# A vision tower on one core: the value-spreading DMAs of the second attention issued from ScalarE's queue instead of SyncE's

## Chip, cores and metric

The kernel runs on one core of a Trainium2 chip. The metric is device time in microseconds of one execution, on chip; lower is better.

## The reference

64 images of 96 x 96 pixels are cut into 36 patches each, so there are 2304 tokens of 192 channels, and 12 heads of 16 channels. Everything is float32.

```python
h = einsum('bld,hd->blh', patches(x), W) + b                      # patch embedding, 768 -> 192
# block 1: layernorm, attention without a softmax
q, k, v = split(n @ Wqkv.T + bqkv)                                # n = layernorm(h)
q, k = rope(rmsnorm(q, g)), rope(rmsnorm(k, g))
h = h + (square(q @ k.T / 16) * causal) @ v @ Wo.T
# block 2: layernorm, router over 8 LoRA experts (top 2), softmax attention
w = top2(softmax(n @ Wg.T + bg))                                  # n = layernorm(h)
q, k, v = split(n @ Wqkv2.T + bqkv2 + 2 * lora(n, w))
h = h + softmax(q @ k.T / 4) @ v @ Wproj.T + bproj
```

## The kernel before

The tokens are handled in two units at once. A *tile* is 128 tokens (18 tiles); projections, layernorms, router and output work by tiles. A *group* is three images, the last two groups two images (22 groups); both attentions work by groups. A tile ends in the middle of an image in most cases, so it touches four or five images.

The kernel is a hand-written software pipeline. Each engine has its own instruction stream, made of a function `step(n)` called for n = 0, 1, 2 and so on; in a step stand a fixed list of operations, each for the tile or group that is a fixed number of steps behind (`front` is for tiles of block 1, `back` for tiles of block 2, `group` for groups). The engines wait for each other by semaphores only, so a step of an engine has no fixed length, and everything in one engine's stream runs in the written order. A step of ScalarE numbered n stands beside step n + 12 of TensorE.

**How values get to the attention.** For one image, three heads by 36 keys are stacked on 108 partitions, so that one matmul serves three heads. The values must therefore lie in a buffer `v1x` (or `v2x`) of 108 partitions in which each head's 36 rows hold only that head's columns. ScalarE copies the projected values from PSUM to `v1` (L663) or `v2` (L723), and then small DMAs from SBUF to SBUF *spread* them: for each image that a tile touches and each of three head rows, one DMA of up to 36 partitions x 64 numbers. That is 12 or 15 DMAs a tile and 80 x 3 = 240 for each attention. Line L302 issues those of the first attention, L314 those of the second, both from SyncE's queue, called SPq in the profile. The same queue carries the input tiles (L286) and the output stores (L319). The order in SyncE's step is: load, spread of values 1, store, spread of values 2.

**Who waits for what.** TensorE's `values1` (L448) waits for `v1_spread`, and `values2` (L602) for `v2_spread`. There are four buffers of each of `v1x` and `v2x`. `values1` of a group follows the projection of its last tile by one step; `values2` uses values whose spreads stand two or more steps earlier.

**ScalarE's step** is, in order: router exp, copy q2, square qk, copy v2 (L723), copy z1, copy scores 2 (L754), copy cat (L715), copy k1 (L684), copy q1 (L673), copy qk2 (L727), copy nmT (L759), copy x2T, copy k2, squares, probs, copy xnT, copy v1 (L663).

**TensorE's step** begins with the projection of q and k of the second attention (L510, L511, L513), then `values2` (L596, L602), the patch embedding of a tile (`tokens`, L369, 12 matmuls), and `turn_nm`, a transpose at L355 (all transposes have this line). PSUM bank 2 is shared by the projected q and k, the projected values and this transpose, and so `turn_nm` waits until ScalarE has copied q and k out:

```python
        ps_qk2 = banks[2][:, 0:2 * D]
        ps_v2 = banks[2][:, 0:D]
        ps_nmT = banks[2]

            def turn_nm(g):
                after(qk2_copied, backs(g + 3))
                after(v2_copied, backs(g + 2))
                after(nmT_copied, groups(g - 1))
                pe.wait_ge(low_set, g + 1)
```

After it come the transposes of x2 and qk2, `scores1` (L432), `shift` (L580), the gate, the projections of the first attention, `values1`, `scores2` (L551), the transposes of cat, `output1` (L463) and the transposes of s2.

Of the kernel before, what the change touches and what calls it, by code (L numbers as in the profile page):

```python
# [5 lines left out]
def vit_tower(nc, x_tiles, w_tok, b_tok, w_qkv1, w_o1, g_rows, rope_rows, causal_keep, head_rows,  # L6
# [17 lines left out]
    S = causal_keep.shape[1]  # L24
    IMAGES = TILES * P // S
    CH = 2
    HH = H // (2 * CH)
    C = D // CH
    PB = P // 2
# [12 lines left out]
    NV = 4  # L42
    NW = 4
# [4 lines left out]
    GROUPS = [(3 * i, 3) for i in range(IMAGES // 3 - 1)] + [(IMAGES - 4, 2), (IMAGES - 2, 2)]  # L48
# [6 lines left out]
    def group_of(token):  # L55

        return sum(1 for first, _ in GROUPS if first * S <= token) - 1
# [16 lines left out]
    def front(n, op):  # L74
        if n in FRONT_STEP:
            op(FRONT_STEP.index(n))

    def back(n, op):
        if n in BACK_STEP:
            op(BACK_STEP.index(n))  # L80

    def group(n, op):
        if 0 <= n < NG:
            op(n)
# [7 lines left out]
    def images_of(t):  # L92

        found = []
        for m in range(P * t // S, (P * t + P - 1) // S + 1):
            first, last = max(m * S, P * t), min((m + 1) * S, P * t + P)
            found.append((m, first - m * S, first - P * t, last - first))
        return found
# [3 lines left out]
    for g in range(NG):  # L102
        parts = sum(1 for t in range(TILES) for m, _, _, _ in images_of(t) if group_of(m * S) == g)
        SPREAD.append(16 * HH * parts + (SPREAD[g - NV] if g >= NV else 0))

    with ExitStack() as ctx:
# [3 lines left out]
        def sbs(name, shape, dtype=fp32, n=NB):  # L110
            return [sb(f"{name}_{i}", shape, dtype) for i in range(n)]

        def sem(name):
            return ctx.enter_context(nc.semaphore(name))
# [65 lines left out]
        v2 = sbs("v2", [P, HH, PB], n=NW)  # L180
        v2x = sbs("v2x", [KEYS, 3, HH * PB], n=NV)
# [46 lines left out]
        zeros_set = sem("zeros_set")  # L228
# [21 lines left out]
        t2_done, v2_done, v2_copied = sem("t2_done"), sem("v2_done"), sem("v2_copied")  # L250
        v2_spread = [sem(f"v2_spread{i}") for i in range(NV)]
# [4 lines left out]
        prob_set, z2_done, rden_set, z2_set = sem("prob_set"), sem("z2_done"), sem("rden_set"), sem("z2_set")  # L256
# [3 lines left out]
        ZEROS = 2 * NV + 1  # L260
        PADS = NB + len({6, 6})

        def loads(t):

            return 16 * (t // NB + 1)
# [15 lines left out]
        @block.sync  # L281
        def _(sp):
            def load(t):
                if t >= NB:
                    sp.wait_ge(tok_done, t - NB + 1)
                sp.dma_start(x_sb[t % NB][:, :, :], x_tiles[t]).then_inc(x_in[t % NB], 16)  # L286

            def load_next(t):

                if t + NB < TILES:  # L290
                    load(t + NB)

            def spread1(t):
                if t == 0:
                    sp.wait_ge(zeros_set, ZEROS)
                sp.wait_ge(v1_copied, t + 1)
                for m, j, row, count in images_of(t):
                    g = group_of(m * S)
                    if g >= NV:
                        sp.wait_ge(z1_done, g - NV + 1)  # L300
                    for h in range(HH):
                        sp.dma_start(v1x[g % NV][h * S + j:h * S + j + count, m - GROUPS[g][0], h * PB:(h + 1) * PB],  # L302
                                     v1[t % NW][row:row + count, h, :]).then_inc(v1_spread[g % NV], 16)

            def spread2(t):
                if t == 0:
                    sp.wait_ge(zeros_set, ZEROS)
                sp.wait_ge(v2_copied, t + 1)
                for m, j, row, count in images_of(t):
                    g = group_of(m * S)  # L310
                    if g >= NV:
                        sp.wait_ge(z2_done, g - NV + 1)
                    for h in range(HH):
                        sp.dma_start(v2x[g % NV][h * S + j:h * S + j + count, m - GROUPS[g][0], h * PB:(h + 1) * PB],  # L314
                                     v2[t % NW][row:row + count, h, :]).then_inc(v2_spread[g % NV], 16)

            def store(t):
                sp.wait_ge(out_set, t + 1)
                sp.dma_start(out[t], out_sb[t % NB][:, :]).then_inc(out_stored[t % NB], 16)  # L319

            for i in range(CK // 2):
                c = slice(2 * i, 2 * i + 2)
                sp.dma_start(tok_w[:, c, :], w_tok[:, c]).then_inc(tok_in[i], 16)
            sp.dma_start(qkv1_w0[:, :], w_qkv1[0:P]).then_inc(qkv1_in, 16)
            sp.dma_start(qkv1_w1[:, :], w_qkv1[P:D + 1]).then_inc(qkv1_in, 16)
            load(1)
            sp.dma_start(hmask[:, :], head_rows).then_inc(hmask_in, 16)
            sp.dma_start(o1_w[:, :, :], w_o1).then_inc(o1_in, 16)
            sp.dma_start(gate_w0[:, :], w_gate[0:P]).then_inc(gate_in, 16)
            sp.dma_start(gate_w1[:, :], w_gate[P:D + 1]).then_inc(gate_in, 16)  # L330
            load(2)
            sp.dma_start(qkv2_w0[:, :], w_qkv2[0:P]).then_inc(qkv2_in, 16)
            sp.dma_start(qkv2_w1[:, :], w_qkv2[P:D + 1 + E]).then_inc(qkv2_in, 16)
            sp.dma_start(lora_sb[:, :], w_lora).then_inc(qkv2_in, 16)
            sp.dma_start(shift_in[:, :, :], shift_heads).then_inc(shift_in_set, 16)
            sp.dma_start(sum_w[:, :], sum_heads).then_inc(last_in, 16)
            sp.dma_start(o2_w[:, :, :], w_o2).then_inc(last_in, 16)
            sp.dma_start(proj_b[:, :], b_proj.broadcast_to([P, D])).then_inc(last_in, 16)

            def step(n):  # L340
                front(n, load_next)
                front(n - 2, spread1)
                back(n - 9, store)
                back(n - 5, spread2)

            for n in range(NG + 9):
                step(n)
            for i in range(NB):
                sp.wait_ge(out_stored[i], loads(TILES - NB + (i - TILES) % NB))
# [295 lines left out]
        def _(act):  # L645
# [71 lines left out]
            def copy_v2(t):  # L717
# [4 lines left out]
                        act.wait_ge(v2_spread[g % NV], SPREAD[g])  # L722
                copy(v2[t % NW][:, :, :].rearrange("t h e -> t (h e)"), ps_v2).then_inc(v2_copied, 1)  # L723

            def copy_qk2(t):
                act.wait_ge(qk2_done, t + 1)
                copy(qk2[t % NB][:, :], ps_qk2).then_inc(qk2_copied, 1)  # L727
# [39 lines left out]
            def step(n):  # L767
                back(n - 14, router_exp)
                back(n - 15, copy_q2)
                front(n - 11, square_qk)  # L770
                back(n - 15, copy_v2)
                group(n - 13, copy_z1)
                group(n - 17, copy_s2)
                back(n - 14, copy_cat)
                front(n - 12, copy_k1)
                front(n - 12, copy_q1)
                back(n - 14, copy_qk2)
                group(n - 17, copy_nmT)
                back(n - 13, copy_x2T)
                back(n - 14, copy_k2)  # L780
                group(n - 12, squares)
                group(n - 17, probs)
                front(n - 10, copy_xnT)
                front(n - 11, copy_v1)
# [12 lines left out]
            for n in range(NG + 17):  # L797
                step(n)
# [381 lines left out]
```

## Time and profile before

| | us |
|---|---|
| three runs | 425.77, 429.74, 432.39 |
| their median | 429.74 |
| the profiled execution, its own time | 429.19 |
| its span, first to last instruction | 427.4 |
| mean granted clock of TensorE | 0.891 of full |

The span leaves out 1.8 us of the execution. The profile lists for each engine its busy time and what ended its idle time; issuing a DMA isn't counted as busy, and stands on a queue of its own, SPq for SyncE and ACTq for ScalarE. "PEclk" is TensorE's granted clock: 1.00 is 2.4 GHz and 0.50 is 1.2 GHz.

### The profile page before, as it was taken

What the parts mean: (1) busy time and instruction counts of PE and PEld (TensorE: products, weight loads), DVE (VectorE), ACT (ScalarE), POOL (GpSimd) and SP (SyncE); (2) the same over time, 40 slices, a digit from 0 to 9 for tenths busy, and PEclk for the clock granted to TensorE, in tenths of its full rate; (3) what the DMA queues carried; (4) which work ended last, traced back from release to release, by engine and by line L of the source; (5) the groups of instructions that cost most, each with busy time, mean ns of one, the idle gap of its engine ahead of it and who ended that gap; (6) DMA issues with size and microseconds to landing.
All of it is one profiled execution on the core that took longest, in us unless ns stands there. A gap on an engine that the chain in (4) does not pass through costs nothing.

```text
span 427.4 us, 8442 instructions
## 1 busy us (share of the span) xinstructions
PE 358.8 (84%) x2866; PEld 305.8 (72%) x2866; DVE 221.8 (52%) x702; ACT 137.1 (32%) x396; POOL 136.3 (32%) x108
## 2 busy tenths in 40 slices
PE   4689789999967686899999777999995990999875
PEld 3477657988757575798898666888884880987654
DVE  1267455547633736356575292666661760545633
ACT  1023245443431224233344222345352250213310
POOL 0568256425511523231354060544420510110000
PEclk9999899999996969599999896999996897569955
DMA  7711110010110101001021010000000000001000
GB/s 224 233 48 47 46 47 12 13 46 10 48 47 12 45 20 48 21 19 46 20 55 49 12 47 21 11 21 19 9 21 10 18 13 10 21 18 28 20 17 18
DMA packets 27742, 15.93 MB, mean 37 GB/s; under 512 B 20843, under 2 KB 25004, under 8 KB 27702
## 3 DMA queue, kind: packets, MB, share of 16 engines
q1 hardware_dynamic: 26574, 14.66, 13.2%
q10 hardware_dynamic: 1128, 0.74, 0.8%
q8 instruction: 25, 0.41, 0.4%
q14 instruction: 15, 0.12, 0.1%
HBM read 10.06 MB, written 1.77 MB: 28 GB/s over the span
## 4 chain that ended last, share of the span: by engine, by line
PE 41%; SPq 40%; POOL 4%; issue 4%; DMA 4%; DVE 2%; ACT 1%; ACTq 0%
SPq L302 21%; SPq L314 18%; PE bank L551 6%; PE bank L355 6%; PE bank L448 5%; DMA v1x<-v 4%; PE bank L369 4%; PE bank L602 3%; PE bank L463 3%; POOL rms L1054 2%; PE bank L596 2%; PE bank L615 2%; PE bank L510 2%; PE bank L511 2%; PE bank L513 2%
## 5 line engine op out<-in xcount | busy, mean ns | idle before, releaser
L1054 POOL TENSOR_TENSOR rms<-ms,minus_half 128x24 f32<-128x24 f32 x18 | 76.6, 4258 | 3.8 <-DVE ms L828 3.8
L448 PE MATMUL bank<-pat,v1x 108*48 108x36 f32 x512 | 27.6, 266 | 44.9 <-DMA v1x<-v 43.0
L448 PEld LDWEIGHTS bank<-pat,v1x 108*48 108x48 f32 x512 | 25.3, 185 | 55.7 <-issue 55.7
L887 DVE TENSOR_TENSOR h<-bank,h 128x192 f32<-128x192 f32 x18 | 6.4, 357 | 102.8 <-PE bank L463 102.8
L1049 POOL TENSOR_TENSOR rstd<-var,minus_half 128x1 f32<-128x1 f32 x18 | 9.8, 546 | 154.2 <-DVE var L899 154.2
L369 PE MATMUL bank<-tok_w,x_sb 128*128 128x192 f32 x216 | 45.0, 363 | 7.1 <-DMA tok_w<-in_w_tok 5.9
L369 PEld LDWEIGHTS bank<-tok_w,x_sb 128*128 128x128 f32 x216 | 39.7, 212 | 9.9 <-DMA x_sb<-in_x_tiles 4.1
L1062 POOL TENSOR_TENSOR pat<-pat,keep 108x432 f32<-108x432 f32 (+1 forms) x22 | 24.9, 1134 | 51.7 <-ACT pat L690 51.7
L972 DVE RECIPROCAL rden<-bank 128x216 f32<-128x216 f32 (+1 forms) x22 | 32.2, 1464 | 17.2 <-PE bank L602 17.2
L551 PE MATMUL bank<-q,k 96*108 96x72 f32 x256 | 37.6, 311 | 2.0 <-DVE k L868 1.2
L551 PEld LDWEIGHTS bank<-q,k 96*108 96x108 f32 x256 | 34.1, 220 | 3.5 <-ACT prob L764 1.4
L432 PE MATMUL bank<-q,k 96*108 96x72 f32 x256 | 28.1, 260 | 0.2 <-DVE k L868 0.2
L602 PEld LDWEIGHTS bank<-prob,v2x 108*48 108x48 f32 x512 | 26.8, 184 | 1.5
L432 PEld LDWEIGHTS bank<-q,k 96*108 96x108 f32 x256 | 27.0, 178 | 0.9 <-issue 0.8
L701 ACT COPY z1T<-bank 128x216 f32<-128x216 f32 (+5 forms) x24 | 7.4, 319 | 62.0 <-PE bank L448 62.0
L602 PE MATMUL bank<-prob,v2x 108*48 108x36 f32 x512 | 25.6, 256 | 0.0
L868 DVE TENSOR_TENSOR k<-k2T,hmask 96x324 f32<-96x324 f32 (+2 forms) x48 | 24.4, 551 | 0.6 <-ACT k2T L748 0.6
L759 ACT CAST nmT<-bank 24x108 fp32r<-24x108 f32 (+1 forms) x22 | 5.2, 235 | 55.4 <-PE bank L355 55.4
L754 ACT COPY s<-bank 108x432 f32<-108x432 f32 (+1 forms) x22 | 11.2, 507 | 32.5 <-PE bank L551 32.5
L463 PE MATMUL bank<-o_w,z1T 128*128 128x192 f32 x72 | 21.1, 431 | 0.5 <-ACT z1T L701 0.5
L1071 POOL TENSOR_TENSOR h1b<-h,proj_b 128x192 f32<-128x192 f32 x18 | 11.2, 621 | 29.8 <-DVE out_sb L991 29.8
L955 DVE TENSOR_REDUCE nm<-bank 108x12 f32<-108x432 f32 (+1 forms) x22 | 13.2, 601 | 13.5 <-PE bank L355 13.5
(109 smaller groups left out, 736.8 us busy)
## 6 DMA issues: line engine op xcount, KB each, us to landing
x_sb<-in_x_tiles SPq DMA_DIRECT2D x17, 384.0 KB, 3.5
v1x<-v SPq DMA_DIRECT2D x144, 9.0 KB
v2x<-v SPq DMA_DIRECT2D x144, 9.0 KB
out_h<-out_sb SPq DMA_DIRECT2D x18, 96.0 KB, 1.8
tok_w<-in_w_tok SPq DMA_DIRECT2D x3, 192.0 KB, 3.6
qkv_w<-in_w_qkv SPq DMA_DIRECT2D x2, 288.0 KB
x_sb<-in_x_tiles ACTq DMA_DIRECT2D x3, 128.0 KB, 3.2
o_w<-in_w_o SPq DMA_DIRECT2D x2, 192.0 KB, 8.6
```

The lines of the kernel that those rows point to most:

```text
L302: sp.dma_start(v1x[g % NV][h * S + j:h * S + j + count, m - GROUPS[g][0], h * PB:(h + 1) * PB], v1[t % NW][row:row + count, h, :]).then_in ...
L314: sp.dma_start(v2x[g % NV][h * S + j:h * S + j + count, m - GROUPS[g][0], h * PB:(h + 1) * PB], v2[t % NW][row:row + count, h, :]).then_in ...
L355: return nc.tensor.transpose(dst, src, ident[0:n, 0:n])
L369: mm = nc.tensor.matmul(ps_tok, x_sb[t % NB][:, c, :], tok_w[:, c, :], start=(c == 0), stop=(c == CK - 1))
L432: mm = nc.tensor.matmul(dst[:, c, :, i * S:(i + 1) * S], k1[g % NB][:, c, i, :], q1[:, c, :, at:at + S], start=True, stop=True)
L448: mm = nc.tensor.matmul(ps_z1[half * PB:half * PB + HH * DH, (c * n + i) * S:(c * n + i + 1) * S], v1x[g % NV][:, i, cp::CP], pat[g % NB][ ...
L463: mm = nc.tensor.matmul(ps_y1, z1T[:, c, at:at + P], o1_w[:, c, :], start=(c == 0), stop=(c == CH - 1))
L551: mm = nc.tensor.matmul(dst[:, c, :, i * S:(i + 1) * S], k2[g % NB][:, c, i, :], q2[:, c, :, at:at + S], start=(c == 0 and i == 0), stop=F ...
L602: mm = nc.tensor.matmul(ps_z2[half * PB:half * PB + HH * DH, (c * n + i) * S:(c * n + i + 1) * S], v2x[g % NV][:, i, cp::CP], prob[g % NB] ...
L972: nc.vector.reciprocal(rden[g % NB][:, :, 0:n], pairs(ps_z2[:, CH * n:2 * CH * n])).then_inc(rden_set, 1)
L1054: nc.gpsimd.tensor_tensor(rms[t % NB][:, :], ms[t % NB][:, :], minus_half[:, :], ALU.pow)\
L1062: nc.gpsimd.tensor_tensor(rows, rows, keep[:, :].unsqueeze(1).broadcast_to([KEYS, CP * GROUPS[g][1], S]), ALU.mult).then_inc(pat_set, 1)
```

## The change

The function `spread2` is moved from SyncE's stream to ScalarE's. The 240 DMAs, their sources, destinations and semaphores are the same. On ScalarE they stand behind the copy of cat and ahead of the copies of k1, q1 and qk2, in each step that has a `back` tile at n - 15: 18 steps of 12 or 15 DMAs.

```diff
@@ block.sync
-            def spread2(t):
-                if t == 0:
-                    sp.wait_ge(zeros_set, ZEROS)
-                sp.wait_ge(v2_copied, t + 1)
-                for m, j, row, count in images_of(t):
-                    g = group_of(m * S)
-                    if g >= NV:
-                        sp.wait_ge(z2_done, g - NV + 1)
-                    for h in range(HH):
-                        sp.dma_start(v2x[g % NV][...], v2[t % NW][row:row + count, h, :]).then_inc(v2_spread[g % NV], 16)
...
                 back(n - 9, store)
-                back(n - 5, spread2)
@@ block.scalar
+            def spread2(t):
+                if t == 0:
+                    act.wait_ge(zeros_set, ZEROS)
+                act.wait_ge(v2_copied, t + 1)
+                for m, j, row, count in images_of(t):
+                    g = group_of(m * S)
+                    if g >= NV:
+                        act.wait_ge(z2_done, g - NV + 1)
+                    for h in range(HH):
+                        act.dma_start(v2x[g % NV][...], v2[t % NW][row:row + count, h, :]).then_inc(v2_spread[g % NV], 16)
...
                 group(n - 17, copy_s2)
                 back(n - 14, copy_cat)
+                back(n - 15, spread2)
                 front(n - 12, copy_k1)
                 front(n - 12, copy_q1)
                 back(n - 14, copy_qk2)
```

On ScalarE, one step in the middle of the program reads as follows before (s is the copied second scores, q here q1, and the number behind a name is its buffer):

```order
L754 COPY s_2<-bank 108x432
L715 COPY catT<-bank 128x256
L684 COPY k1T<-bank 96x2x128
L673 ACTIVATE q<-bank,hmask 96x2x128 x2
L727 COPY qk_0<-bank 128x384
L759 CAST nmT<-bank 24x108
L706 COPY x2T<-bank 128x256
L748 COPY k2T<-bank 96x2x128
```

The same step in the changed kernel, whose line numbers are shifted:

```order
L753 COPY s_2<-bank 108x432
L702 COPY catT<-bank 128x256
L721 DMA v2x<-v_1 8x64 x3
L721 DMA v2x<-v_1 36x64 x9
L721 DMA v2x<-v_1 12x64 x3
L671 COPY k1T<-bank 96x2x128
L660 ACTIVATE q<-bank,hmask 96x2x128 x2
L726 COPY qk_0<-bank 128x384
L758 CAST nmT<-bank 24x108
L693 COPY x2T<-bank 128x256
L747 COPY k2T<-bank 96x2x128
```

The 15 DMAs of one tile now stand between the copy of cat and the copies of k1, q1 and qk; nothing else on ScalarE has moved.

On SyncE, a stretch in the middle of the program before:

```order
L319 DMA out_h<-out_sb 128x192
L314 DMA v2x<-v_2 24x64 x3
L314 DMA v2x<-v_2 36x64 x6
L314 DMA v2x<-v_2 32x64 x3
L286 DMA x_sb<-in_x_tiles 128x768
L319 DMA out_h<-out_sb 128x192
L314 DMA v2x<-v_3 4x64 x3
L314 DMA v2x<-v_3 36x64 x9
L314 DMA v2x<-v_3 16x64 x3
L286 DMA x_sb<-in_x_tiles 128x768
L302 DMA v1x<-v_3 32x64 x3
```

The same stretch in the changed kernel:

```order
L307 DMA out_h<-out_sb 128x192
L286 DMA x_sb<-in_x_tiles 128x768
L307 DMA out_h<-out_sb 128x192
L286 DMA x_sb<-in_x_tiles 128x768
L302 DMA v1x<-v_3 32x64 x3
L302 DMA v1x<-v_3 36x64 x6
L302 DMA v1x<-v_3 24x64 x3
```

Only the input tiles, the stores and the spreads of the first attention are left on SyncE; those of the second are gone from between them. The streams of TensorE, VectorE and GpSimd are the same in both kernels.

## Rows read from the trace of the kernel before

**Rows 1.** Page, busy time of each engine, share of the span, instructions.

```profile
PE 358.8 (84%) x2866; PEld 305.8 (72%) x2866; DVE 221.8 (52%) x702; ACT 137.1 (32%) x396; POOL 136.3 (32%) x108
```

**Rows 2.** Page, the chain that ended last, by engine and by line.

```profile
PE 41%; SPq 40%; POOL 4%; issue 4%; DMA 4%; DVE 2%; ACT 1%; ACTq 0%
SPq L302 21%; SPq L314 18%; PE bank L551 6%; PE bank L355 6%; PE bank L448 5%; DMA v1x<-v 4%; PE bank L369 4%; PE bank L602 3%; PE bank L463 3%; POOL rms L1054 2%; PE bank L596 2%; PE bank L615 2%; PE bank L510 2%; PE bank L511 2%; PE bank 
```

**Rows 3.** Waits of all engines: us in total, times, longest.

```profile
PE bank L448 <- DMA v1x<-v: 43.0, 10, 10.1
```

**Rows 4.** Lines L302 and L314: min/median/max ns, first and last start.

```profile
L302 SPq DMA_DIRECT2D v1x<-v x240: 518/714/2117, 26.3 to 365.7; - x120
...
L314 SPq DMA_DIRECT2D v2x<-v x240: 518/714/1409, 79.2 to 409.8; - x120
```

**Rows 5.** Timeline of SP's queue, 180 to 220 us: start us, us, what.

```profile
186.04 11.16 SPq L314 DMA_DIRECT2D v2x<-v  x15
...
210.26 8.90 SPq L314 DMA_DIRECT2D v2x<-v  x12
```

**Rows 6.** Timeline of ScalarE, 209 to 226 us.

```profile
209.35 0.38 ACT L715 COPY catT<-bank 128x256 f32<-128x256 f32 x1
212.15 0.48 ACT L727 COPY qk<-bank 128x384 f32<-128x384 f32 x1 [2.41 <-PE bank L513]
...
219.46 0.32 ACT L663 COPY v<-bank 128x192 f32<-128x192 f32 x1 [0.28 <-PE bank L407]
...
224.64 0.38 ACT L715 COPY catT<-bank 128x256 f32<-128x256 f32 x1
224.90 0.38 ACT L684 COPY k1T<-bank 96x256 f32<-96x256 f32 x1
225.16 0.84 ACT L673 ACTIVATE q<-bank,hmask 96x256 f32<-96x256 f32 x2
```

**Rows 7.** Timeline of TensorE, 195 to 250 us.

```profile
213.57 2.22 PE L369 MATMUL bank<-tok_w,x_sb 128*128 128x192 f32 x12
215.63 0.26 PE L355 MATMUL bank<-ident,nm 108*24 108x108 f32 x1
```

**Rows 8.** Timeline of the start of the program, 0 to 8 us.

```profile
0.73 1.36 ACTq L788 DMA_DIRECT2D x_sb<-in_x_tiles  x3
...
0.74 1.38 SPq L323 DMA_DIRECT2D tok_w<-in_w_tok  x3
...
4.05 1.90 ACTq L793 DMA_DIRECT2D keep<-in_causal_keep  x1
...
5.99 1.28 ACT L795 ACT_TABLE_LOAD   x1 [5.99 <-issue]
```

**Rows 9.** Timeline of TensorE, two of its waits for values.

```profile
45.47 1.28 PE L448 MATMUL bank<-pat,v1x 108*48 108x36 f32 x24 [2.64 <-DMA v1x<-v]
...
259.03 1.30 PE L448 MATMUL bank<-pat,v1x 108*48 108x36 f32 x24 [4.89 <-DMA v1x<-v]
```

**Rows 10.** Chain in order of time, 191 to 195 and 260 to 266 us: start, us.

```profile
191.90 1.29 PE bank L551 x12
...
193.41 0.65 PE bank L463 x4
194.06 0.81 PE bank L355 x8
...
260.34 2.37 PE bank L551 x12
...
263.13 1.28 PE bank L463 x4
264.41 1.56 PE bank L355 x8
```

**Rows 11.** Windows: stretch, us, then busy (x) of PE, PEld, DVE, ACT, POOL; PEclk; DMA; GB/s.

```profile
253.00:259.00 6.00, 1.14 (x4) 0.38 (x2) 2.76 (x11) 0.59 (x3) 0.59 (x1) 1.00 0.06 10
259.00:261.00 2.00, 1.97 (x28) 1.93 (x29) 0.00 (x0) 0.40 (x2) 0.00 (x0) 0.50 0.08 14
```

More of the change, by code:

```diff
@@ L303, in spread1 @@
                                      v1[t % NW][row:row + count, h, :]).then_inc(v1_spread[g % NV], 16)
-            def spread2(t):
-                if t == 0:
-                    sp.wait_ge(zeros_set, ZEROS)
-                sp.wait_ge(v2_copied, t + 1)
-                for m, j, row, count in images_of(t):
-                    g = group_of(m * S)
-                    if g >= NV:
-                        sp.wait_ge(z2_done, g - NV + 1)
-                    for h in range(HH):
-                        sp.dma_start(v2x[g % NV][h * S + j:h * S + j + count, m - GROUPS[g][0], h * PB:(h + 1) * PB],
-                                     v2[t % NW][row:row + count, h, :]).then_inc(v2_spread[g % NV], 16)
             def store(t):
@@ L723, in copy_v2 @@
                 copy(v2[t % NW][:, :, :].rearrange("t h e -> t (h e)"), ps_v2).then_inc(v2_copied, 1)
+            def spread2(t):
[7 more added lines that the diff above has]
+                    for h in range(HH):
+                        act.dma_start(v2x[g % NV][h * S + j:h * S + j + count, m - GROUPS[g][0], h * PB:(h + 1) * PB],
+                                     v2[t % NW][row:row + count, h, :]).then_inc(v2_spread[g % NV], 16)
             def copy_qk2(t):
```

## The prediction

> **What bounds the kernel now.** I read the chain that ended last first, because the busy table misleads here: TensorE is busy 84% of the span and ScalarE 32% [rows 1], and SyncE does not appear, since issuing isn't counted. The chain gives 41% to TensorE and 40% to SyncE's queue, 21% at L302 (values 1) and 18% at L314 (values 2) [rows 2]. So the second question is what that queue does all the time. Its two lines hold 240 DMAs each, at a median of 714 ns, the first at 26.3 us, the last at 409.8 us [rows 4]. A burst of 15 takes 11.16 us and one of 12 takes 8.90 us [rows 5], that is 0.74 us for each DMA with the gap behind it, and 480 x 0.74 = 355 us in 384. The queue is full. A tile costs it two bursts, about 20 us, while an undisturbed step takes 15.3 us, from one copy of cat at 209.35 us to the next at 224.64 us [rows 6]. The third view, the waits, shows what this costs: L448 waits 43.0 us in ten waits for the values of the first attention [rows 3], which stand in the same queue. `values2` doesn't appear as a waiter for its values; it has steps to spare. Last I looked at the clock. Behind a wait of 4.89 us [rows 9] TensorE's granted clock is 0.50, after 1.00 in the wait itself [rows 11].
>
> So there are two costs in the kernel now that a free SyncE would take away: the waits, and the half clock behind them. L551, L463 and eight transposes took 1.29 + 0.65 + 0.81 = 2.75 us in an undisturbed step, and 2.37 + 1.28 + 1.56 = 5.21 us behind the wait, so 2.5 us are lost each time [rows 10]. Eight of the ten waits are of 2.6 us or more (the first of them is 2.64 us [rows 9]), the other two under a microsecond. An estimate of the kernel with no such wait is 427.4 - 43.0 - 8 x 2.5 = 364 us of span.
>
> **What is taken from SyncE.** 240 issues, 178 us of its queue. What is left there is 240 spreads and the loads and stores: some 11 us a tile, against steps of 15 us and more. L448 needs the values one step after they are copied, with a burst of 9 to 12 us and a landing; that fits from now on. I take the 43 us of waits and the 20 us behind them as gone: -63 us. Loads of input tiles and stores come earlier and are on no path.
>
> **What is added on ScalarE.** By its busy share ScalarE has room: 137 us of work and 178 us of issues are 315 us in 427. But it runs in order, and the question is who waits for the instruction behind the burst. First the price of an issue there. At the start both queues issue side by side: three loads in 1.36 us on ScalarE's queue and three in 1.38 us on SyncE's, 0.45 us each [rows 8]. So an issue costs the same on either. The nearest row for the spread itself is the median of 714 ns of the same DMAs [rows 4], and I take the bursts as they are, 8.90 and 11.16 us, 10.0 us in the mean over the 18 tiles (240 x 0.75 / 18). The bounds are 0.45 us for each from the loads, and 1.90 us, which one issue on ScalarE's queue took [rows 8]. The latter stood alone, and I don't carry it over 240. And does ScalarE compute while its queue issues? Its first table load starts at 5.99 us, with the idle time before it put down to issue, and the last issue before it ran from 4.05 us for 1.90 us, to 5.95 us [rows 8]. It waited for its own issues. So a burst is a hole in ScalarE.
>
> Now the place of the hole. Take the end of the copy of cat, 209.35 + 0.38 = 209.73 us [rows 6], as zero. Before, the copy of qk ran at 212.15 us, as soon as its matmul was done [rows 6], and TensorE went on without a pause: its 12 patch matmuls from 213.57 us, then the transpose of nm at 215.63 us [rows 7], +5.9 us. That transpose may not start before the copy of qk has ended, as both use bank 2. With the burst ahead of it, the copy of qk ends at +0.05 (the gap to the first issue) + 10.0 (burst) + 1.1 (copies of k1 and q1, from 224.90 to 226.00 us) + 0.48 (its own) [rows 6], and TensorE answers 0.06 us later: +11.7 us. It stands still from +5.9 to +11.7: 5.8 us in a mean step, 4.7 us behind 12 DMAs and 6.9 us behind 15. Nothing later in TensorE's stream can be drawn forward, since all of it stands behind this transpose; k1, q1, nmT and x2T, which the next matmuls need, come from behind the burst as well. VectorE is delayed too (its split of k1 waits for the copy of k1), by about as much, so it adds little.
>
> Over 18 bursts this is 18 x 5.8 = 104 us. In seven of these steps TensorE has no patch matmuls to cover with (2.1 us each, +15 us), and in six ScalarE has no k1 and q1 to copy (-1.1 us each, -7 us): 112 us.
>
> **The clock behind the new stalls.** They are as long as the waits that go, and those were followed by the half clock. I price them alike, 2.5 us each, at 16 of 18 places (at the last two the clock is low now already): +40 us.
>
> **The sum.** 427.4 - 43.0 - 20 + 112 + 40 = 516 us of span, and with the 1.8 us outside it 518 us. The profiled execution (429.19 us) is 0.5 us under the median of the three runs, so nothing is shifted for that. What the change does is to swap ten waits for 18 longer ones, and a queue with nothing to compute for an engine with sixteen copies a step.
>
> **Where the Trainium skill speaks.** The rows say that issuing is the dearest thing in this kernel: 480 issues of 0.71 us in one queue [rows 4]. The Trainium skill (DMA: Bandwidth & Descriptors, Issuing engines are not separate DMA queues) says that starting DMAs from several engines saves only the sequencer's time to start them, usually small against the transfer. Here that time is the large part, so the page would allow the gain of the first rival below. The same skill (Perfetto Trace Analysis, DMA Instruction — HWDGE) says that the block which makes the descriptors is locked for one instruction at a time and shared by the two sequencers. That speaks against this change even more than my sum, and is the third rival below.
>
> **Rivals.**
> *ScalarE's idle time hides the bursts.* It is 68% idle [rows 1], and if its queue issued beside its copies, or if TensorE had other work at that place, only the gain would be left: 364 + 1.8 = 366 us, faster by 15%. It decides if the copy of k1 can start within some 3 us of the copy of cat. Against it stand the table load that waited for the issues, and bank 2. Chance 0.08.
> *An issue of a spread on ScalarE costs 0.45 us*, as the loads did. A mean burst is then 6.0 us, the stall 6.0 + 1.7 - 5.9 = 1.8 us, 18 times 32 us, and with the +8 us of the special steps 40 us; half of the stalls would be long enough for the clock, 20 us: 364 + 40 + 20 + 1.8 = 426 us, no change. But the same DMAs cost 0.71 us on a queue that costs the same for loads. Chance 0.06.
> *The two queues hold each other up.* The spreads of the first attention start at the copy of v1, at 219.46 + 0.32 us, 4.2 us behind the transpose of nm, and run for 10 us; the next copy of cat ends 9.4 us behind it, at 225.02 us [rows 6, 7]. So 4.8 us of SyncE's burst fall on ScalarE's. If only one can issue at a time, ScalarE's burst grows by 4.8 us at some 15 tiles: 72 us more, 590 us. For it: at 4 us in the program single issues of both queues were long (one of 1.90 us [rows 8]). Against it: the loads ran side by side at 0.45 us. Chance 0.14.
> *The forecast*, with the clock at half behind most stalls or (478 us) behind none: 0.72.
>
> **How the numbers follow.** The time is that of the forecast, 518 us. The low end is the forecast without any clock loss and a little shorter bursts, 470 us; the high end, 595 us, just takes in the price of the third rival. Outside lie the hidden case, the cheap issue and what may go beyond the third rival, together under 0.2. Faster by over 2% holds the first rival and a little of the second, 0.09; within 2%, about what a measurement of this kernel can tell from no change, is the rest of the second, 0.04; slower 0.87.
>
> **What would show it.** In the profile after: ScalarE's queue with 240 DMAs at about 0.71 us; the wait of L448 for its values gone; on TensorE a new idle time of 4 to 7 us, some 18 times, in front of the transpose behind L369, ended by ScalarE's copy of qk or of k1; SyncE's queue half empty; the share of ScalarE's queue in the chain near 35%; a mean clock under 0.89. The forecast is wrong if ScalarE's copies run between its own issues, if an issue there is far from 0.71 us, if L302's DMAs are longer while ScalarE issues, or if TensorE's clock stays at 1.00 behind the stalls.

## The result, and the profile after

The changed kernel takes 546.32 us (median of 4 runs, 537.84 to 550.88) against 429.52 us (4 runs). The ratio is 1.264, with a 95% interval of 1.239 to 1.290. Ratios and their intervals, here and below, are taken from the fast runs alone (within 1.5% of the quickest of the same kernel) and medians from all runs, so a ratio can differ a little from the quotient of two medians. The profiled execution, the quickest of the four, took 537.84 us with a span of 536.0 us and a mean granted clock of 0.785 (before 0.891).

The page of the changed kernel: the busy time, the granted clock in 40 slices, and the chain that ended last, by engine and by line.

```profile
PE 404.2 (75%) x2866; PEld 347.7 (65%) x2866; DVE 219.9 (41%) x702; ACT 137.4 (26%) x396; POOL 135.2 (25%) x108
...
PEclk9697996858969699597786969959767585778755
...
PE 57%; ACTq 24%; ACT 4%; POOL 3%; issue 3%; SPq 3%; DVE 2%; DMA 0%
ACTq L721 24%; PE bank L342 8%; PE bank L419 6%; PE bank L538 6%; PE bank L435 5%; PE bank L602 4%; PE bank L589 3%; SPq L302 3%; PE bank L567 3%; PE bank L379 2%; PE bank L450 2%; PE bank L380 2%; PE bank L523 2%; PE bank L583 2%; POOL rms
```

SyncE's queue had 40% of the chain [rows 2] and has 3%; ScalarE's queue, which had nothing, has 24% at L721, the moved issues, where the prediction expected near 35%. TensorE is busy for 404 us where it was for 359 us [rows 1], with the same matmuls: a first sign that they ran at a lower clock.

The waits of the changed kernel: us in total, times, longest.

```profile
ACT k1T L671 <- issue: 119.2, 12, 11.6
DVE k L868 <- ACT k1T L671: 92.6, 13, 10.6
PE bank L342 <- ACT qk L726: 81.8, 14, 8.4
...
PE bank L567 <- ACT nmT L758: 12.0, 4, 6.6
...
PE bank L419 <- DVE k L868: 11.4, 3, 5.7
...
PE bank L435 <- DMA v1x<-v: 3.2, 2, 2.6
```

The wait of L448 for its values (43.0 us in ten [rows 3]) is down to 3.2 us; the line is L435 now. In its place TensorE waits 81.8 us in 14 waits at L342 for the copy of qk, 12.0 us for nmT and 11.4 us for VectorE's split of k1: 105.2 us, all of it behind bursts. The first of these lines says that the copy of k1 stood behind issues for 119.2 us in twelve steps.

What an issue costs on either queue, min/median/max ns:

```profile
L302 SPq DMA_DIRECT2D v1x<-v x240: 547/714/1842, 27.3 to 438.5; - x120
...
L721 ACTq DMA_DIRECT2D v2x<-v x240: 542/729/1497, 72.3 to 510.3; - x120
```

A burst in the timeline (start us, us, what):

```profile
275.61 0.52 ACT L753 COPY s<-bank 108x432 f32<-108x432 f32 x1 [0.94 <-PE bank L538]
...
275.89 0.77 ACTq L721 DMA_DIRECT2D v2x<-v  x1
276.02 0.38 ACT L702 COPY catT<-bank 128x256 f32<-128x256 f32 x1
...
276.69 8.39 ACTq L721 DMA_DIRECT2D v2x<-v  x11
...
280.25 2.22 PE L356 MATMUL bank<-tok_w,x_sb 128*128 128x192 f32 x12
...
285.18 0.37 ACT L671 COPY k1T<-bank 96x256 f32<-96x256 f32 x1 [8.78 <-issue]
285.45 0.83 ACT L660 ACTIVATE q<-bank,hmask 96x256 f32<-96x256 f32 x2
...
286.17 0.47 ACT L726 COPY qk<-bank 128x384 f32<-128x384 f32 x1
...
286.70 0.35 PE L342 MATMUL bank<-ident,nm 108*24 108x108 f32 x1 [4.23 <-ACT qk L726]
```

From top to bottom: the first DMA is issued while the copy of the second scores still runs, ahead of the copy of cat, then eleven more up to 285.08 us, and only then the copies of k1, q1 and qk. TensorE has done its patch matmuls long before (280.25 + 2.22 us) and starts the transpose of nm at 286.70 us, after 4.23 us of nothing. That is the stall that the prediction placed there, to the instruction.

The windows around it: stretch, length, then busy time (and instructions) of PE, PEld, DVE, ACT and POOL, the granted clock, DMA share and GB/s.

```profile
282.00:284.00 2.00, 0.47 (x3) 0.17 (x2) 0.00 (x0) 0.00 (x0) 0.00 (x0) 1.00 0.26 34
284.00:286.00 2.00, 0.00 (x0) 0.00 (x0) 0.42 (x2) 0.82 (x3) 0.00 (x0) 0.66 0.55 187
...
288.00:292.00 4.00, 4.00 (x22) 4.00 (x22) 2.75 (x9) 1.73 (x4) 1.10 (x1) 0.50 0.00 0
...
294.00:296.00 2.00, 2.00 (x9) 1.74 (x8) 0.60 (x2) 0.00 (x0) 0.10 (x1) 0.78 0.08 13
296.00:298.00 2.00, 2.00 (x29) 1.41 (x28) 0.22 (x1) 0.79 (x3) 0.67 (x1) 1.00 0.03 5
```

The clock falls to 0.50 within the stall and is still there 8 us after TensorE has begun again (the window from 294 us has a mean of 0.78, so about half of it is low); it is at 1.00 from 296 us. Behind the wait shown of the kernel before, the slow instructions ended 7 us after the wait, at 264.41 + 1.56 = 265.97 us [rows 9, 10].

### The profile page after: what moved, and what is told of

Read it like the earlier page. It is cut to its first block, busy times and chain, and to the rows that moved or that the text cites. A ratio compares the mean times of both kernels' runs of the same rounds, so it can differ in the third digit from the quotient of the medians.

```text
span 536.0 us, 8442 instructions
## 1 busy us (share of the span) xinstructions
PE 404.2 (75%) x2866; PEld 347.7 (65%) x2866; DVE 219.9 (41%) x702; ACT 137.4 (26%) x396; POOL 135.2 (25%) x108
## 4 chain that ended last, share of the span: by engine, by line
PE 57%; ACTq 24%; ACT 4%; POOL 3%; issue 3%; SPq 3%; DVE 2%; DMA 0%
ACTq L721 24%; PE bank L342 8%; PE bank L419 6%; PE bank L538 6%; PE bank L435 5%; PE bank L602 4%; PE bank L589 3%; SPq L302 3%; PE bank L567 3%; PE bank L379 2%; PE bank L450 2%; PE bank L380 2%; PE bank L523 2%; PE bank L583 2%; POOL rms L1054 2%
## 5 line engine op out<-in xcount | busy, mean ns | idle before, releaser
L342 PE MATMUL bank<-ident,nm 108*24 108x108 f32 (+1 forms) x22 | 6.8, 307 | 76.2 <-ACT qk L726 75.7
L868 DVE TENSOR_TENSOR k<-k1T,hmask 96x324 f32<-96x324 f32 (+2 forms) x48 | 19.5, 449 | 92.6 <-ACT k1T L671 92.6
L342 PEld LDWEIGHTS bank<-ident,nm 108*24 108x24 f32 (+1 forms) x22 | 2.1, 93 | 79.5 <-ACT qk L726 78.6
L419 PE MATMUL bank<-q,k 96*108 96x72 f32 x256 | 41.3, 336 | 11.4 <-DVE k L868 11.4
L419 PEld LDWEIGHTS bank<-q,k 96*108 96x108 f32 x256 | 40.5, 252 | 12.6 <-issue 12.3
L671 ACT COPY k1T<-bank 96x256 f32<-96x256 f32 (+1 forms) x20 | 6.7, 346 | 124.5 <-issue 119.2
L435 PEld LDWEIGHTS bank<-pat,v1x 108*48 108x48 f32 x512 | 25.0, 185 | 15.6 <-issue 15.6
L538 PE MATMUL bank<-q,k 96*108 96x72 f32 x256 | 32.6, 283 | 2.0 <-DVE k L868 1.2
L538 PEld LDWEIGHTS bank<-q,k 96*108 96x108 f32 x256 | 29.8, 195 | 3.2 <-ACT prob L763 1.3
L435 PE MATMUL bank<-pat,v1x 108*48 108x36 f32 x512 | 27.5, 264 | 4.1 <-DMA v1x<-v 3.2
L567 PE MATMUL bank<-nmT,shift_w 128*108 128x108 f32 (+1 forms) x88 | 19.4, 367 | 12.0 <-ACT nmT L758 12.0
L567 PEld LDWEIGHTS bank<-nmT,shift_w 128*108 128x108 f32 x88 | 16.9, 276 | 12.7 <-ACT nmT L758 12.7
```

The costliest lines, as they stand in the source:

```text
L342: return nc.tensor.transpose(dst, src, ident[0:n, 0:n])
L419: mm = nc.tensor.matmul(dst[:, c, :, i * S:(i + 1) * S], k1[g % NB][:, c, i, :], q1[:, c, :, at:at + S], start=True, stop=True)
L435: mm = nc.tensor.matmul(ps_z1[half * PB:half * PB + HH * DH, (c * n + i) * S:(c * n + i + 1) * S], v1x[g % NV][:, i, cp::CP], pat[g % NB][ ...
L538: mm = nc.tensor.matmul(dst[:, c, :, i * S:(i + 1) * S], k2[g % NB][:, c, i, :], q2[:, c, :, at:at + S], start=(c == 0 and i == 0), stop=F ...
L567: mm = nc.tensor.matmul(ps_s2[0:KEYS, cp * n:(cp + 1) * n], shift_w[:, cp, :], nmT[g % NB][:, 0:n], start=False, stop=(cp == CP - 1), skip ...
```

## Experiments

**Leave the spread out.** All 240 DMAs and the waits on them are taken out of the changed kernel, so the second attention works on values of zero. This gives the floor under both kernels.

```diff
-                back(n - 15, spread2)
...
-                pe.wait_ge(v2_spread[g % NV], SPREAD[g])
```

> The 240 spreads of the second attention are left out altogether, with the waits on them (its values are then zeros; the rest runs as in the changed kernel). My theory: without SyncE's second burst and without ScalarE's, TensorE sets the pace, 427.4 - 43.0 - 8 x 2.5 = 364 us of span, 366 us of time, and L435 waits for its values no longer. Rival: the waits in the kernel before hid others (a GpSimd chain, VectorE), and the time stays above 395 us.

Measured: 371.39 us (369.88 to 373.09), 0.867 of the kernel before, 0.860 to 0.875. The chain by engine, and the busy times:

```profile
PE 83%; SPq 4%; POOL 3%; DVE 3%; issue 1%; ACT 1%; DMA 0%; ACTq 0%
...
PE 343.0 (93%) x2866; PEld 291.0 (79%) x2866; DVE 222.2 (60%) x702; ACT 137.2 (37%) x396; POOL 136.3 (37%) x108
```

TensorE has 83% of the chain. From here on 371 us is the floor, and the changed kernel lies 175 us above it by the medians, or 165.6 us by the two spans (536.0 - 370.4).

The second line splits such differences in two, since all three kernels have the same 2866 matmuls: what TensorE's busy time grows by is matmuls that ran slower, and what its idle time grows by is waiting. The kernel before is 57.0 us of span above the floor: 358.8 - 343.0 = 15.8 us are slower matmuls and 68.6 - 27.4 = 41.2 us waiting. The prediction had 20 and 43 us, so its floor of 366 us was 5 us too low mostly because it priced the clock of the kernel before too high. The rival, other waits behind those, has at most some 2 us. The changed kernel has 404.2 - 343.0 = 61.2 us of slower matmuls and 131.8 - 27.4 = 104.4 us of waiting, together the 165.6 us.

**Is it bank 2, or any hole in ScalarE?** The burst goes one place down.

```diff
-                back(n - 15, spread2)
                 front(n - 12, copy_k1)
                 front(n - 12, copy_q1)
                 back(n - 14, copy_qk2)
+                back(n - 15, spread2)
                 group(n - 17, copy_nmT)
```

> The burst stands one place later, behind the copies of k1, q1 and qk2. Theory A, any hole of 10 us in ScalarE's stream costs about the same, as TensorE needs a copy of ScalarE's every few us: the wait moves from the transpose of nm to the shift (nmT), 540 us within 3%. Theory B, it is the shared bank 2 alone that makes the hole cost: 18 stalls of 5.8 us and their clock go, about 400 us.

Measured: 525.87 us, 1.228 (1.220 to 1.236), some 20 us less than the changed kernel. The waits:

```profile
ACT nmT L758 <- issue: 163.9, 17, 11.5
...
PE bank L567 <- ACT nmT L758: 103.1, 19, 9.0
```

Theory A holds, though the time is near the low end of its 540 us within 3%, and B falls. The copy of qk is ahead of the burst and TensorE passes the transpose of nm; two operations later it needs nmT, and waits 103.1 us for it where it had waited 105 us in all. My prediction named bank 2 as what held TensorE. It did, at that place, but freeing it is worth little, because the next copy stands behind the same hole. TensorE is idle for 134.9 us here and for 131.8 us in the changed kernel, so the stalls did not get shorter; what the run gained is 17 us of TensorE's busy time (387.0 for 404.2 us), the clock's part. Why the clock lost less behind this wait wasn't tried.

**Does the size of the hole count, or the number of issues?** All 240 stay on ScalarE, as a list from which each of seven places in a step takes one to four (the expectation says eight), 12 in all.

```diff
+                issue2(2)
                 front(n - 11, square_qk)
                 back(n - 15, copy_v2)
+                back(n - 15, queue2)
                 group(n - 13, copy_z1)
+                issue2(1)
                 group(n - 17, copy_s2)
                 back(n - 14, copy_cat)
-                back(n - 15, spread2)
                 front(n - 12, copy_k1)
                 front(n - 12, copy_q1)
+                issue2(2)
                 back(n - 14, copy_qk2)
+                issue2(4)
                 group(n - 17, copy_nmT)
                 back(n - 13, copy_x2T)
                 back(n - 14, copy_k2)
+                issue2(1)
                 group(n - 12, squares)
                 group(n - 17, probs)
+                issue2(1)
                 front(n - 10, copy_xnT)
                 front(n - 11, copy_v1)
+                issue2(1)
```

> All 240 spreads stay on ScalarE, but one to four at a time in eight places of its step, most of them where it waited before. Theory: the price was the size of the hole, not the queue. ScalarE then carries 12 issues (9 us) and 6 us of copies in a step, 15 to 17 us, and stalls on TensorE are under 3 us: 385 to 430 us. Rival: each issue on ScalarE delays the chain wherever it stands, 240 x 0.75 us on top of 366 us: 500 us or more.

Measured: 383.79 us (381.09 to 384.70), 0.896 of the kernel before, 0.889 to 0.902. Its timeline around the place where the burst had been:

```profile
202.63 1.17 ACTq L727 DMA_DIRECT2D v2x<-v  x1
...
203.89 0.48 ACT L732 COPY qk<-bank 128x384 f32<-128x384 f32 x1 [1.41 <-PE bank L500]
203.95 3.25 ACTq L727 DMA_DIRECT2D v2x<-v  x4
...
207.67 0.24 ACT L764 CAST nmT<-bank 24x108 fp32r<-24x108 f32 x1 [3.30 <-PE bank L342]
```

Four issues run from 203.95 to 207.20 us, and the copy of nmT that follows starts at 207.67 us, after 3.30 us of idle time that its transpose ended, not the queue. The issues lie in a gap that ScalarE had anyway. The chain by engine:

```profile
PE 72%; ACTq 10%; SPq 4%; POOL 3%; issue 2%; DVE 2%; ACT 2%; DMA 0%
```

So 240 issues on ScalarE cost 12 us above the floor in pieces and 175 us in bursts. The theory holds, with a time just under the 385 us where its range began, and the rival falls by more than 100 us.

**How does the cost grow with the burst?** A third of the DMAs (the first head row) goes back to SyncE at its old place, the rest stays in one burst on ScalarE.

```diff
@@ block.sync
+            def spread2(t):
...
+                    for h in range(1):
...
+                back(n - 5, spread2)
@@ block.scalar
-                    for h in range(HH):
+                    for h in range(1, HH):
```

> One of the three head rows goes back to SyncE at its old place, the other two (8 or 10 DMAs, 6.7 us in the mean) stay on ScalarE in one burst behind the copy of cat. Theory, the stall is burst + 1.7 - 5.9 us: 2.5 us at 18 places, 45 us, and 8 us for the special steps, on the floor of 370 us: 423 us if the clock stays up behind such short stalls, 470 us if it falls behind most. Rival, the cost goes by the issues on ScalarE alone (546 - 371 = 175 us for 240): 371 + 117 = 488 us.

Measured: 460.55 us (454.07 to 463.65), 1.065, 1.052 to 1.078. The main wait:

```profile
PE bank L356 <- ACT qk L740: 37.1, 13, 4.8
```

With 5.9 and 4.7 us at two other places TensorE stands for 47.7 us; 53 were expected. Two thirds of the burst give half of the cost (89 us above the floor, where the whole burst gives 175 us): the first 5.9 us are covered by TensorE's own work. The total lies near the 470 us of the branch in which the clock falls behind most stalls, and TensorE's busy time is 378.2 us, 35 us above that of the floor.

**The share of the clock.** TensorE is given needless matmuls in the stall, 128 x 192, into a region of PSUM that is overwritten next. First 26 of them, in 16 of its steps:

```diff
+    WARM = 26
...
+            def keep_warm(g):
+                if g + 3 in BACK_STEP:
...
+                    for _ in range(WARM):
+                        nc.tensor.matmul(ps_y1, ident[:, :], o1_w[:, 0, :], start=True, stop=True)
...
+                group(n - 30, keep_warm)
                 group(n - 30, turn_nm)
```

> 26 needless matmuls of 128 x 192 are put ahead of the transpose of nm, where TensorE stands still. They write a region of PSUM that is overwritten next. Theory: the clock stays at 1.00 and the 3.9 us lost behind each stall come back at some 16 places: the profiled 538 us becomes about 476 us. Rival: the half clock lies beside waits that would be there anyway, and the time changes by less than 2% from the changed kernel, or rises by the matmuls themselves.

Measured: 548.43 us, 1.281 (1.272 to 1.291), at a mean clock of 0.916. The time is that of the rival, within 2% of the changed kernel, but it doesn't decide between the two, and the timeline shows why.

```profile
261.07 8.61 PE L570 MATMUL bank<-o_w,ident 128*128 128x192 f32 x52
```

The profile lists 52 records for the 26 matmuls, and they take 8.61 us. They outlast the stall, so what the clock gave back was spent on them. The busy times bear that out: TensorE is busy for 490.7 us, 138.5 us of them in the needless matmuls, which leaves 352 us for the kernel's own, 52 us less than in the changed kernel. With 12 in the same steps:

> As the run with 26 needless matmuls, but with 12. The 26 took 8.6 us at a place where TensorE stood for 4.2 to 7 us, so they made the stall longer while the granted clock rose from 0.79 to 0.92. 12 of them take 4.0 us and fit into every stall. Theory (the half clock behind the stalls costs 3.9 us at some 15 places): 480 to 495 us. Rival (the clock costs nothing, or idle time returns what it takes): 535 us or more.

Measured: 527.07 us, 1.227 (1.217 to 1.236), clock 0.873. Half an answer, above the 495 us of the theory and below the 535 us of the rival. A place where it still fails, in windows and timeline:

```profile
260.00:292.00 32.00, 31.38 (x276) 27.33 (x276) 14.71 (x46) 10.91 (x31) 10.07 (x9) 1.00 0.10 23
...
296.00:298.00 2.00, 0.00 (x0) 0.00 (x0) 0.20 (x1) 0.60 (x2) 0.00 (x0) 0.55 0.20 56
...
288.20 9.11 ACTq L733 DMA_DIRECT2D v2x<-v  x12
...
298.85 2.40 PE L420 MATMUL bank<-q,k 96*108 96x72 f32 x12 [5.24 <-DVE k L880]
```

The clock holds at 1.00 from 260 to 292 us, past a burst that has its matmuls. It falls behind the next one, of 12 DMAs, where no needless matmul stands: TensorE waits 5.24 us for VectorE's split of k1. The condition `g + 3 in BACK_STEP`, a list of the steps that have a `back` tile, is one step off. The copies of qk and nmT in ScalarE's step n belong to TensorE's step n + 13, and the burst of `back(n - 15, spread2)` stands ahead of them, beside the group g with `g + 2 in BACK_STEP`. In both runs five of the 18 bursts had no needless matmuls (the first and four others), and three of the 16 sets of them stood in steps without a burst, for nothing. Behind the bursts of 15 that had them, 12 matmuls left waits of up to 4.6 us. So both the place and the number were fitted to the bursts:

```diff
-                if g + 3 in BACK_STEP:
+                if g + 2 in BACK_STEP:
...
-                    for _ in range(WARM):
+                    for _ in range(12 if len(images_of(BACK_STEP.index(g + 2))) == 4 else 18):
```

> Needless matmuls again, now only in the steps that have a burst: 12 of them (4.0 us) where the burst is of 12 DMAs, 18 (6.0 us) where it is of 15. Theory: the run with 12 everywhere still lost the clock behind the 15-DMA bursts and added 4 us in each step without a burst; sized like this the clock stays at 1.00 and the time falls from 546 us by 3 to 3.8 us at some 16 places: 480 to 500 us. Rival: 520 us or more, the rest of the 60 us that I count to the clock comes from elsewhere (VectorE delayed behind the copy of k1).

and beside it, on the same chip, the changed kernel itself:

> The changed kernel unaltered, on the chip of the run beside it, as its measure: 540 to 550 us.

Measured: 503.05 us (1.175, 1.169 to 1.180, clock 0.920) against 547.33 us (1.279, 1.272 to 1.285, clock 0.786). TensorE's wait for the copy of qk is 20.6 us, where the changed kernel beside it has 82.5 us. The wait, the busy time of this run and of the changed kernel beside it, and the needless matmuls (busy us, mean ns of one record):

```profile
PE bank L342 <- ACT qk L737: 20.6, 10, 6.1
...
PE 448.9 (89%) x3370; PEld 391.6 (78%) x3370; DVE 220.9 (44%) x702; ACT 136.4 (27%) x396; POOL 136.7 (27%) x108
...
PE 410.8 (76%) x2866; PEld 354.4 (65%) x2866; DVE 218.8 (40%) x702; ACT 137.7 (25%) x396; POOL 135.8 (25%) x108
...
L569 PE MATMUL bank<-o_w,ident 128*128 128x192 f32 x504 | 87.1, 332 | 0.0
```

44 us come back from matmuls that compute nothing, so at least 44 us of the change's cost are the clock. The time is just above the upper edge of what I expected (500 us). The busy times show where it went: the kernel's own matmuls take 448.9 - 87.1 = 361.8 us, 49 us less than the 410.8 us beside it. The two profiled spans differ by 39.5 us (542.7 and 503.2 us), so some 10 us of that went into the waits and needless matmuls, which together take longer than the waits alone had. The 361.8 us are still 19 us above the 343.0 us of the floor, with a mean clock of 0.920 against 0.946 there, so that part of the loss was not returned. The first burst had no matmuls beside it; whether that and the waits that are left are all of the rest wasn't tried.

**Another engine as idle.** The same burst from GpSimd's queue, at the end of its step.

```diff
@@ block.gpsimd
                 group(n - 20, mask)
+                back(n - 23, spread2)
```

> The same burst is issued from GpSimd's queue, behind its mask, in place of ScalarE's. GpSimd is as idle as ScalarE (32% busy), but TensorE needs it once or twice in a step, not nine times. Theory (a hole costs by who waits behind it): if an issue costs GpSimd about 1 us, the hole of 13 us delays its next power and mask; with 7.5 us of work in a step it no longer fits in 15.3 us, 440 to 520 us. If an issue costs as little as on the other queues, 380 to 420 us. Rival (the place of issue is all the same): near the 546 us of the changed kernel.

Measured: 387.42 us (384.52 to 389.09), 0.904, 0.899 to 0.909. The issues (min/median/max ns), and a stretch of GpSimd's timeline:

```profile
L1070 POOL DMA_DIRECT2D v2x<-v x240: 484/512/741, 80.7 to 364.4; - x120
```

```profile
195.36 4.18 POOL L1041 TENSOR_TENSOR rms<-ms,minus_half 128x24 f32<-128x24 f32 x1
199.71 1.23 POOL L1049 TENSOR_TENSOR pat<-pat,keep 108x432 f32<-108x432 f32 x1 [0.17 <-ACT pat L677]
200.89 7.64 POOL L1070 DMA_DIRECT2D v2x<-v  x15
208.55 0.66 POOL L1058 TENSOR_TENSOR h1b<-h,proj_b 128x192 f32<-128x192 f32 x1
```

A burst of 15 takes 7.64 us, 0.51 us for each, less than on the two other queues. GpSimd is as idle as ScalarE was, yet the same contiguous burst costs 16 us above the floor there and 175 us on ScalarE. The cheaper issue alone isn't what does it: the two-thirds run had bursts as long on ScalarE (7.24 us for 10 DMAs from 89.58 us on), and cost 89 us. Behind GpSimd's burst stand a bias add and two powers, and TensorE reads none of their results itself. It is idle for 37.5 us in all, 10 us more than without the spread.

**A version that beats both.** The pieces on ScalarE for two of the three head rows, the third on SyncE.

> The spread is shared: one of the three head rows (80 DMAs) goes back to SyncE at its old place, two (160 DMAs) are issued on ScalarE in pieces of one to four, as in the run with pieces. SyncE then has 320 issues, about 240 us, ScalarE 160, about 120 us. Theory: both fit under a step of 15 us, and the time comes to the floor that the run without the spread showed (370 us), 370 to 382 us. Rival: SyncE's second burst makes L435 wait again at times, and it is no better than the 384 us of the pieces alone.

Measured: 377.32 us (376.62 to 378.08), 0.880 of the kernel before, 0.875 to 0.885. It lies 6 us above the floor and is the fastest kernel of the study that computes the whole reference.

## Why the prediction came out as it did

*SyncE's queue is the bound before, and 63 us are to be had.* Right: without the spread the time falls by 57 us, to 371 us; the estimate of 366 us was 5 us too low, 4 us of it in the price of the clock. L435's wait is 3.2 us after.

*An issue costs ScalarE what it costs SyncE.* Right: 729 ns at the median against 714 ns.

*ScalarE computes nothing while its queue issues.* Right for the instruction behind a burst: 8.78 us of idle time ahead of the copy of k1 in the burst shown, put down to issue. The instruction ahead of a burst is another matter: the first DMA started before the copy of cat did.

*The hole costs 5.8 us in a mean step, 112 us in all.* Right in size: 81.8 us in 14 waits is 5.8 us each, and the three places together are 105.2 us. That the mean fits to a tenth is luck; single waits behind the bursts run from 3.5 to 8.4 us, where 4.7 and 6.9 us were expected. Of the two reasons given for it, bank 2 decides where the stall shows, as the second run showed. The other, that nmT and what the next matmuls need come from behind the burst as well, is what keeps its length.

*The clock, 2.5 us at 16 places, 40 us.* This is the term that was mis-sized. TensorE's busy time for the same matmuls is 404.2 us against 343.0 us without the spread, so the term measured 61.2 us, 3.4 us for each of 18 bursts. I had taken the loss from behind the waits of before. The low stretch began there with the 24 small matmuls of L448, which lose next to nothing by it: they took 1.30 us at 259.03 us [rows 9], with the clock at 0.50 [rows 11], and as good as the same undisturbed:

```profile
221.62 1.27 PE L448 MATMUL bank<-pat,v1x 108*48 108x36 f32 x24
```

So some 1.3 us of those 7 us were free, and the loss fell on L551, L463 and the transposes alone. Behind the new stall other matmuls stand in the slow stretch. The chain of the changed kernel and of the kernel before, at the same instructions:

```profile
263.25 1.72 PE bank L342 x7
264.97 2.10 PE bank L419 x12
267.07 0.69 PE bank L567 x4
```

```profile
215.79 0.75 PE bank L355 x7
216.54 1.11 PE bank L432 x12
217.65 0.37 PE bank L580 x4
```

The transposes, the scores and the shift took 1.72 + 2.10 + 0.69 = 4.51 us instead of 0.75 + 1.11 + 0.37 = 2.23 us. That is 2.3 us lost by 267.8 us, and the low clock went on to about 271 us. The matmuls put into the stalls returned 49 us of busy time.

*The sum.* 518 us were forecast and 546 us measured. The profiled execution, against which the sum is to be held, took 538 us. By the spans (536.0 us against 516.4 us) the clock is 21 us of the difference (61 for 40), the floor 6 (370.4 for 364.4), and the stalls are -8 (104 for 112). The median of the changed kernel lies 8 us above its own profiled run, which the sum couldn't know.

*The rivals.* Idle time of ScalarE doesn't hide bursts (366 us), but it does hide pieces (384 us): the rival was wrong about this change and right about a neighbouring one. The cheap issue fell with the 729 ns. That the queues hold each other up fell too. The two bursts here overlap (start us, us, count):

```profile
223.47 11.19 SPq L302 DMA_DIRECT2D v1x<-v  x15
...
229.86 8.20 ACTq L721 DMA_DIRECT2D v2x<-v  x11
```

SyncE's 15 issues took 11.19 us, as 15 took 11.16 us when alone [rows 5], and the 11 on ScalarE took 8.20 us, 0.75 us each, although 4.8 us of the two lie side by side. The Trainium skill (Perfetto Trace Analysis, DMA Instruction — HWDGE) says that the block which makes the descriptors is locked for one instruction at a time and shared by two sequencers; a lock that held for the whole of an issue would have doubled these 4.8 us, and the trace doesn't show it. A lock for a short part of each issue isn't ruled out. What the Trainium skill says elsewhere (DMA: Bandwidth & Descriptors, Issuing engines are not separate DMA queues), that several issuers save just the sequencer's time, is borne out by the mixed kernel: this time was the bound here, and sharing it is worth 12%.

## What to carry to other kernels

A DMA issue is an instruction of the engine that issues it, 0.7 us here (0.5 us on GpSimd), and the next instruction waits for it. Before issues are moved to an "idle" engine, ask how long the longest row of them is against the gap that the engine has at that place, and who waits for the instruction behind it; the same 240 issues cost 175 us in bursts, 12 us in pieces of up to four, and 16 us on an engine from which little is wanted soon. And add to each stall of TensorE what its clock loses behind it, taken from the instructions that will stand there. Where two kernels have the same matmuls, the difference in TensorE's busy time is that loss.

## What the runs showed of the hardware

- Issuing the same SBUF-to-SBUF DMAs took 512 ns on GpSimd's queue, and 714 and 729 ns on SyncE's and ScalarE's; I had expected GpSimd to be the slowest.
- After the stall of 4.23 us shown above, TensorE's granted clock stayed at 0.50 (1.2 GHz) for about 8 us, and matmuls that compute nothing, put into such stalls, made the kernel 44 us faster.
- At 0.50 the 24 matmuls of L448 (36 columns each) took 1.30 us against 1.27 us undisturbed, while the 12 of L551 took 2.37 us against 1.29 us [rows 10].
